# A vision tower's class-token value rows, group 0's values and image tile 4 in another order of issue

## The edit

The class token's six loads, with the wait for their store, are issued behind group 0's store and its twelve loads instead of ahead of them. ScalarE issues image tile 4 behind the copies of group 0's queries, instead of behind the first rounded copy of group 0's normalised tokens. No operation is added or taken out.

```diff
@@ SyncE
             sp.wait_ge(dve_cls_val, 1)
             sp.dma_start(vcls_dram, vcls[:]).then_inc(vcls_stored, 16)
             sp.wait_ge(pool_zero, 1)
+            place_v(0)
             sp.wait_ge(vcls_stored, 16)
             for h in range(HH):
 
                 sp.dma_start(vbd[h * NT + NP:h * NT + NT, :, :, :, h * DK:(h + 1) * DK].rearrange(
                     "p r b f d -> p (r b f) d"), vcls_dram.rearrange(
                         "i (f d) -> (i f) d", f=2)[:, h * DK:(h + 1) * DK].unsqueeze(0)).then_inc(vcls_in, 16)
-            place_v(0)
             for i in range(G + 2):
@@ ScalarE
             high_1(0)
-            load_x(4)
             turned_1(0)
             high_1(1)
             qk_out(0, 1)
...
                 if i == 0:
                     qk_out(0, 0)
+                    load_x(4)
                     qk_out(p, 1)
                 exp(s0)
```

## What the kernel has to compute

```python
h = _L0_tok_ref(x, 16, L0_tok_proj_weight, L0_tok_proj_bias, L0_tok_pinv)      # xp . (pinv . w) + bias: [128, 16, 192]
h = jnp.concatenate([jnp.broadcast_to(cls_tok, (h.shape[0], 1, h.shape[2])), h], axis=1)
h = h + _L0_attn_ref(_layernorm(h, axis=-1), ...)
h = h + _L0_ffn_ref(_layernorm(h, axis=-1), ...)

# attention
qkv = x @ w_qkv + b_qkv
scores = jnp.einsum('bhsd,bhtd->bhst', q, k) / jnp.sqrt(jnp.float32(D_K))
attn = jax.nn.softmax(scores, axis=-1)
ctx = jnp.einsum('bhst,bhtd->bhsd', attn, v)
return ctx @ w_out + b_out
```

## The kernel as it stood

| | before |
|---|---|
| median of 3 runs | 224.06 us (223.97 to 224.38) |
| profiled execution, its own time | 223.67 us |
| its span | 221.9 us |
| PE busy | 210.2 us, 95% of the span |
| DVE busy | 150.0 us, 68% |
| ACT busy | 118.0 us, 53% |
| POOL busy | 35.4 us, 16% |
| granted TensorE clock, 50 to 52 us | 1.00, then 0.95 |
| granted TensorE clock, 52 to 55 us | 0.50 |
| granted TensorE clock, 55 to 57 us | 0.84, then 1.00 |

### Profiler output for the unedited kernel

The page is one execution under the profiler, slowest core; times in us unless marked ns, Lnnn a source line. Parts: engine busy times, 40 slices in busy tenths (PEclk is TensorE's granted clock), DMA queues, the critical chain, the costliest instruction groups (busy, mean ns, idle before and its releaser), DMA issues. The chain is left out here.

```text
span 221.9 us, 5736 instructions
## 1 busy us (share of the span) xinstructions
PE 210.2 (95%) x2301; PEld 191.2 (86%) x2301; DVE 150.0 (68%) x379; ACT 118.0 (53%) x252; POOL 35.4 (16%) x46
## 2 busy tenths in 40 slices
PE   7999999888989999999999999999999998899994
PEld 3776999776889799999999999999999887789894
DVE  1004576766899686968696869687968777757634
ACT  2000404584347941894179517951795498276770
POOL 9002032329312001200130013001300100101000
PEclk9999999996999999999999999999999999999999
DMA  6979984226341130531220122002200031010001
GB/s 177 360 164 362 391 308 160 49 27 182 32 149 36 16 57 3 182 30 44 50 26 0 38 47 29 3 34 50 27 3 23 15 56 18 0 38 3 3 35 53
DMA packets 35226, 18.20 MB, mean 82 GB/s; under 512 B 27776, under 2 KB 32768, under 8 KB 35072
## 3 DMA queue, kind: packets, MB, share of 16 engines
q1 hardware_dynamic: 34144, 15.46, 26.9%
q10 hardware_dynamic: 1056, 2.38, 3.0%
HBM read 14.56 MB, written 3.27 MB: 80 GB/s over the span
## 5 line engine op out<-in xcount | busy, mean ns | idle before, releaser
L1076 POOL TENSOR_TENSOR rstd<-ve,mhalf 128x2 f32<-128x2 f32 (+1 forms) x18 | 12.6, 702 | 164.8 <-DVE ve L824 164.8
L659 ACT ACTIVATE xs<-xn 128x384 fp32r<-128x384 f32 (+1 forms) x18 | 9.1, 505 | 42.7 <-DVE xn L830 42.7
L261 PE MATMUL d<-wf,x_s 128*128 128x192 f32 x168 | 30.6, 333 | 0.6 <-DVE wf L893 0.6
L928 DVE TENSOR_TENSOR gl_lo<-pinv_s,gl_hi 128x512 fp32r<-128x512 f32 (+1 forms) x26 | 17.7, 682 | 17.6 <-ACT gl_hi L675 17.6
L261 PEld LDWEIGHTS d<-wf,x_s 128*128 128x128 f32 x168 | 27.2, 192 | 2.1 <-issue 1.1
L261 PE MATMUL d<-xT,win_hi 128*128 128x256 f32 x138 | 26.2, 286 | 0.0
L871 DVE TENSOR_SCALAR kbd<-kT,mask_s 96x544 f32<-96x544 f32 x48 | 22.1, 527 | 0.0
L261 PE MATMUL d<-w_s,gl_hi 128*128 128x384 f32 x90 | 21.5, 354 | 0.1
L261 PEld LDWEIGHTS d<-xT,win_hi 128*128 128x128 f32 x138 | 20.1, 188 | 1.3 <-ACT xT L655 0.3
L261 PE MATMUL d<-xT,wqkv_hi 128*96 128x256 f32 (+1 forms) x90 | 19.3, 294 | 1.0 <-ACT xT L655 1.0
L671 ACT ACTIVATE pinv_s<-d,bin_s 128x256 f32<-128x256 f32 x46 | 19.1, 465 | 1.1 <-PE d L261 1.0
(11 more groups left out here) (138 smaller groups left out, 435.8 us busy)
## 6 DMA issues: line engine op xcount, KB each, us to landing
x_s<-xt SPq DMA_DIRECT2D x6, 768.0 KB, 7.9
wt_s<-wt SPq DMA_DIRECT2D x8, 288.0 KB, 4.8
x_s<-xt ACTq DMA_DIRECT2D x2, 768.0 KB, 6.5
v_dram<-wt_s SPq DMA_DIRECT2D x8, 192.0 KB, 2.1
vbd<-v_dram SPq DMA_DIRECT2D x96, 16.0 KB, 2.0
out_p<-wt_s SPq DMA_DIRECT2D x8, 192.0 KB, 1.9
wt_s<-win SPq DMA_DIRECT2D x1, 1152.0 KB, 8.2
pinv_s<-pinvt SPq DMA_DIRECT2D x8, 128.0 KB, 5.2
```

Source lines behind the costliest of these rows:

```text
L261: return pe.matmul(out, lhsT, rhs, start=start, stop=stop)
L659: return act.activation(xs[:, at:at + n, 0, :], xn[:, at:at + n, :], ACT.Copy)
L928: dve.tensor_tensor(gl[1][:, at, cols], gl_raw[:, n % 2, 0:k * w].rearrange("p (c n) -> p c n", c=k), gl[0][:, at, cols].bitcast(F32), ALU ...
L1076: pool.tensor_tensor(rstd[:, ln, at:at + n], ve[:, ln, at:at + n], mhalf[:, 0:n], ALU.pow).then_inc(pool_rstd, 1)
```

## Forecast, written ahead of the run

It took TensorE's first values product to be bound by SyncE's issues: store at 38.6 us, twelve loads, six more, landing 1.1 to 2.9 us behind 50.73; taking 1.9, it predicted 225.9 us, range 224.7 to 227.4.

## Timing with the edit

The edit cost 1.6% of the run time.

| | before | changed |
|---|---|---|
| median | 224.01 us (4 runs, 222.83 to 224.38) | 227.49 us (4 runs, 226.32 to 228.52) |
| ratio to before | | 1.0163, 95% interval 1.010 to 1.0225 |
| profiled execution, its own time | 223.67 us | 228.52 us |
| its span | 221.9 us | 226.7 us |
| mean granted clock over the span | 0.992 | 0.985 |

The account below looks back on a forecast made before the run.

Parts of the forecast that it names:

- Group 0's store: On SyncE's list, the store goes out at about 38.6 us instead of 39.45 us, a gain of 0.85 us.
- The six issues: On SyncE, six class loads behind the twelve value loads take 3.8 us, the last landing 2.1 us after its issue begins.
- The twelve value loads: On SyncE, group 0's twelve issues take 5.7 us (group 1's pace) to 7.5 us (group 0's), ending at 46.5 to 48.3 us.
- upper bound: First values product on TensorE 2.9 us behind 50.73 us, the last class load landing at 53.6 us.
- The longer idle time's effect on the clock: Behind TensorE's gap, already at half clock from 52 to 55 us, a longer gap could add some tenths.
- slack in VectorE's chain: Slack in VectorE's chain could take back as much as the longer gap adds, some tenths.
- Group 1's loads: Group 1's store and loads, behind the same SyncE list, move by as much and neither add nor give back.
- The rival: Strongest way to no loss: eighteen issues at 0.45 us, product at 51.0 us, masks give back 0.5 us; 223.9 us.
- the main sum: On SyncE: store at 38.6 us, twelve issues, six more in 3.8 us, the last landing at 51.8 to 53.6 us.
- Moving tile 4: Moving tile 4 to about 42 us frees transfers at 31 to 36 us that TensorE doesn't wait for.

## Looking back

### Why the prediction had the direction right and the size too small

The prediction said that SyncE's list of DMA issues sets the start of group 0's product of probabilities and values, which holds, and forecast a loss of 1.9 us, 225.9 us, in a range that ended at 227.4. The measured loss is 3.5 us, 227.49 us. Two terms of its sum were too small: the time to issue group 0's twelve value loads, and the half clock behind TensorE's longer idle time. Times below that compare two traces are counted from the start of the last product that TensorE does ahead of that idle time, an embedding product.

The main cause: SyncE issues the six loads of the class token's value rows, 3.74 us, behind group 0's twelve value loads, and the first product of probabilities and values needs all eighteen. Before, these issues lay mostly in time in which SyncE waited for the values anyway. TensorE's idle time ahead of that product grew from 1.72 to 4.64 us. With this reordering alone the kernel took 226.59 us against 223.62 us, ratio 1.0146; with image tile 4 alone moved it showed no loss, ratio 1.0027 (0.9982 to 1.0072); and with the six loads issued by GpSimd instead, everything else as changed, the idle time was 1.18 us and the loss was gone, ratio 1.0021 (0.9983 to 1.006).

Point by point:

- Group 0's store would go out 0.85 us earlier, since nothing stands ahead of it. Right: it went out 8.20 us ahead of the start of that embedding product, and 7.34 us before, 0.86 us earlier.
- The six issues would take 3.8 us and the last would land 2.1 us behind its start. Right: 3.74 us and about 2.1 us.
- The twelve value loads would take 5.7 to 7.5 us to issue. This is the first term that was mis-sized. The lower figure was the pace of group 1's loads; group 0's took 7.60 us in the changed kernel and 6.75 to 7.71 us in all eight traces. Near the middle of its bounds, the prediction put the first values product 1.9 us later, where it came 2.92 us later. Its own upper bound, 2.9 us, was worked out from the very row that had measured these loads (7.49 us), and that row should have carried the case. That the upper bound came out almost to the digit is in part luck: in the kernel before, one issue had held SyncE for 2.09 us; in the changed kernel the longest was 1.57 us, but tile 4's transfer ran beside the loads and two more issues took 0.81 and 0.83 us instead of 0.45. The prediction had named tile 4 there as its reason for 1.9 us, without a price for it.
- The longer idle time's effect on the clock would be some tenths, and slack in VectorE's chain would take as much back: a net of zero. This is the second term: the two parts had their signs right, but they did not cancel. TensorE was at 1.2 GHz for 6.8 us instead of 3.4 us. From the first values product to the next group's scores it took 7.54 us, before 6.41 us: 1.13 us more. Slack took back only about 0.35 us (a wait of 0.29 us for VectorE's context behind those scores is gone), so that 2.92 + 1.13 - 0.35 = 3.7 us stand at the end of the trace. That the clock is a cost of its own was shown by filling the idle time with products of zeros: the values product started no earlier, the clock stayed at 2.4 GHz, the next scores came 5.08 us behind it, and the trace was 1.5 us shorter. The baseline was off as well: the prediction took the half clock from 52 to 55 us in the profiled execution as what the kernel before always pays. In 19 of 28 other executions of it the mean clock was 0.997 or more (median 223.3 us), in 3 it was 0.983 to 0.985 (225.4 us), and in all ten of the changed kernel 0.985. So against the usual execution of the kernel before the clock may cost more than 1.13 us; how much is not shown, since no trace of such an execution was kept.
- Group 1's loads would move by as much and neither add nor give back. Right in the changed kernel, where TensorE waits for nothing new there; with the gap filled, TensorE ran ahead and did wait 0.70 us for them.
- The rival, eighteen issues at 0.45 us each, a product at 51.0 us and 0.5 us given back by faster masks, did not occur: the class loads took 0.59 us each and the value loads 0.63 us on average. (Counted like the main sum, with the last landing 2.1 us behind the start of its issue, its product would have come at about 50.6 us.) The masks did get faster, 2.87 us for 4.30, but TensorE waited for them in neither kernel, so they gave nothing back.
- Moving tile 4 would free transfers that TensorE doesn't wait for. That holds for the changed kernel. But with the class loads left ahead of the store the same move took TensorE's idle time from 1.72 to 0.88 us, since the class loads could begin sooner and SyncE was ready when the values were. In the medians it brought nothing that can be seen: waits for VectorE of 0.90 and 0.94 us, before none and 0.29 us, stand behind the idle time. And in the changed kernel tile 4's new place costs some tenths of a microsecond on SyncE's list, as said above.

The Trainium skill, "TensorE: Matmul & The Clock Gate", section Terms, puts the cost of throttled time at that time multiplied by the share of pulses withheld. By that rule the estimate is (6.8 - 3.4) / 2 = 1.7 us more than before; the trace shows 1.13 us; part of the difference is that the clock had fallen 0.7 us before TensorE had work again.

The Trainium skill, "DMA: Bandwidth & Descriptors", section Issuing engines are not separate DMA queues, says that issuing from several engines saves only the time to initiate the transfers, which is usually small beside the transfers. Here it was not small: six initiations took 3.74 us, one such 4 KB load landed in 2.0 us, and moving the initiations to another engine removed the loss.

What stays open: why one of group 0's twelve value loads holds SyncE for 1.4 to 2.1 us in every trace, where group 1's twelve take 5.7 to 5.8 us together in all; how much tile 4's transfer beside them costs in the whole time (value loads 7.56 to 7.71 us with it, 6.75 to 7.49 us without it, while the medians don't tell the two apart); and why the clock fell in some executions of the kernel before and not in most.

### What to carry to other kernels

Count the issues of an engine that starts many small DMAs as work, about half a microsecond each here, and ask in which waits of that engine they lie: issues that fill a wait for data are free, and the same issues put behind the data lengthen the path by their own time, less what the data gain by going first (3.74 less 0.86 us here, where 2.92 us were measured). When a change makes TensorE wait, price the half clock behind the idle time as a term of its own, and look at the mean clock of several executions before taking one profile's as the baseline. Where a row has measured the very same instructions, take its duration and not a later, faster group's. If one engine's list is full, an idle engine can take the issues.

### What the runs showed of the hardware

- The fall of the clock went with the length of the gap, but not strictly. Idle times of 0.88, 0.96 and 1.18 us ahead of the first values product were followed by no fall; 1.72 us by 3.4 us at 1.2 GHz; 4.08, 4.64 and 4.76 us by 6.8 us; and another 4.08 us by only 3.4 us, with the first product still at full clock (0.87 us). These are one execution each, and executions of one kernel differ: the mean clock of the kernel before was anything from 0.983 to 1.000.
- One of group 0's value loads held SyncE for 1.4 to 2.1 us in all eight traces, with tile 4's transfer beside it or not, where the usual issue took 0.45 us. With that 768 KB transfer beside them, the two issues ahead of it took 0.67 to 0.91 us each.
- GpSimd issued the six class loads in 3.16 us, SyncE in 3.74 us.
- VectorE and GpSimd both took longer when they ran together. VectorE made group 1's masks in 2.87 us in the changed kernel, where GpSimd's splitting of a weight ended 0.5 us after they began, and in 4.30 us before and 4.59 us with tile 4 alone moved, where it ran beside them throughout; group 0's, beside no GpSimd work, took 2.55 us. GpSimd's eight instructions took 4.43 us in the changed kernel and 5.66 and 5.97 us in the other two.
